# A LayerNorm's inverse root and pairs, moved between half-stages of an FFN kernel

**Profile.** One profiled execution on the slowest core, in us unless ns is written; L12 is line 12 of the kernel. 1 busy time (PEld: TensorE's weight loads), 2 busy tenths in 40 slices (PEclk: granted clock), 3 DMA queues, 4 the chain that ended last, 5 costly groups with the idle time before them and its releaser, 6 DMA issues.

```text
span 4663.3 us, 70619 instructions; the slowest of 8 cores (4641.8 to 4663.3 us)
## 1 busy us (share of the span) xinstructions
PE 4520.6 (97%) x21528; PEld 2054.6 (44%) x21528; DVE 3229.6 (69%) x5581; ACT 1243.6 (27%) x2103; POOL 87.8 (2%) x138
## 2 busy tenths in 40 slices
PE   7998899999999999999999999999999999999999
PEld 3443344444444444444444444544444444444444
DVE  3565567777778775677767867677777786667765
ACT  2011123222222213422222221432222222232222
POOL 1000000000000000000000000000000000000000
PEclk9999999999999999999999999999999999999999
DMA  9667563465755542457575553255756554334644
GB/s 137 145 145 198 141 175 105 165 211 181 210 180 175 192 135 79 149 177 207 176 215 178 173 175 111 69 186 187 206 181 196 179 165 155 107 97 159 196 163 152
DMA packets 258476, 761.72 MB, mean 163 GB/s; under 512 B 21312, under 2 KB 115520, under 8 KB 257600
## 3 DMA queue, kind: packets, MB, share of 16 engines
q10 hardware_dynamic: 94464, 532.19, 34.2%
q1 hardware_dynamic: 132320, 137.97, 10.0%
q0 software_dynamic: 31328, 87.04, 10.0%
HBM read 687.39 MB, written 123.21 MB: 174 GB/s over the span
## 4 chain that ended last, share of the span: by engine, by line
PE 89%; DMA 6%; DVE 2%; issue 1%; ACT 1%; SPq 0%; ACTq 0%; DVEq 0%; POOL 0%; POOLq 0%
PE BANK L881 42%; PE BANK L928 21%; PE BANK L838 14%; PE BANK L1034 5%; PE BANK L851 3%; DMA RNG<-wgu_b 3%; PE BANK L890 3%; DMA RNG<-wgu 1%; DMA XSM<-xb 1%; DMA wgu_b<-RNG 1%; PE BANK L816 1%; PE BANK L829 1%; DMA xb<-XSM 0%; ACT R L1164 0%; SPq L673 0%
## 5 line engine op out<-in xcount | busy, mean ns | idle before, releaser
L881 PE MATMUL BANK<-XN,RNG 128*128 128x512 bf16 x5568 | 1330.5, 381 | 30.9 <-DMA RNG<-wgu_b 29.4
L881 PE MATMUL BANK<-R,RNG 128*128 128x512 bf16 x4176 | 1024.1, 380 | 23.0 <-DVE BANK L1528 20.5
L881 PEld LDWEIGHTS BANK<-XN,RNG 128*128 128x128 bf16 x5568 | 543.3, 98 | 705.2 <-issue 64.3
L838 PE MATMUL BANK<-XN,RNG 128*128 128x512 bf16 x3072 | 674.1, 379 | 0.0
L928 PE MATMUL BANK<-WD,H 128*128 128x512 bf16 x2784 | 641.4, 380 | 18.1 <-ACT R L1164 8.4
L881 PEld LDWEIGHTS BANK<-R,RNG 128*128 128x128 bf16 x4176 | 405.1, 98 | 532.2 <-issue 55.9
L928 PE MATMUL BANK<-WD,R 128*128 128x512 bf16 x2088 | 486.8, 380 | 24.6 <-DVE R L1596 23.2
L838 PEld LDWEIGHTS BANK<-XN,RNG 128*128 128x128 bf16 x3072 | 297.8, 98 | 347.6
L1115 ACT ACTIVATE R<-BANK 128x512 f32<-128x512 f32 x348 | 207.8, 597 | 901.2 <-PE BANK L881 901.1
L928 PEld LDWEIGHTS BANK<-WD,H 128*128 128x128 bf16 x2784 | 270.7, 98 | 356.0 <-issue 36.3
L1528 DVE TENSOR_TENSOR BANK<-BANK,R 128x512 f32<-128x512 f32 x348 | 242.1, 696 | 201.5 <-PE BANK L881 197.2
(11 more groups left out here) (98 smaller groups left out, 3098.0 us busy)
## 6 DMA issues: line engine op xcount, KB each, us to landing
RNG<-wgu_b ACTq DMA_DIRECT2D x348, 896.0 KB, 6.6
WD<-wd_b ACTq DMA_DIRECT2D x196, 768.0 KB, 8.5
xb<-XSM SPq DMA_DIRECT2D x76, 512.0 KB, 3.8
XSM<-xb SPq DMA_DIRECT2D x304, 128.0 KB, 6.4
o<-X POOLq DMA_DIRECT2D x30, 1024.0 KB, 7.3
RNG<-wvq_b ACTq DMA_DIRECT2D x56, 512.0 KB, 4.0
wgu_b<-RNG SPq DMA_DIRECT2D x24, 896.0 KB, 8.1
RNG<-wgu POOLq DMA_DIRECT2D x36, 512.0 KB, 11.5
```

The source lines that it names most:

```text
L838: mm = t.matmul(out, w[:, 128 * k:128 * (k + 1)], XN[u][:, T * k + 512 * g:T * k + 512 * (g + 1)], start=(k == 0), stop=(k == KC - 1))
L881: mm = t.matmul(out, w[:, 128 * k:128 * (k + 1)], x, start=(k == 0 and j in FIRST), stop=(k == 3), skip_group_check=(j not in FIRST))
```

**Starting point.**

| | before |
|---|---|
| time, median of 3 runs | 4667.7 us (lowest 4666.07) |
| span of the profiled execution, slowest core | 4663.3 us |
| span of the profiled execution, fastest core | 4641.8 us |
| TensorE busy | 4520.6 us (97%) |
| VectorE busy | 3229.6 us (69%) |
| ScalarE busy | 1243.6 us (27%) |
| granted TensorE clock, mean per core | 0.992 to 0.995 |
| chain that ended last: PE, DMA, DVE | 89%, 6%, 2% |

**Reference program.**

```python
x = x + 0.5 * ffn(layernorm(x), w_gate, w_up, w_down)
x = x + attn(layernorm(x), Wq, Wv, Wo, Wg, beta, ln_gamma, ln_beta)
x = x + 0.5 * ffn(layernorm(x), w_gate, w_up, w_down)

def layernorm(x):                       # per token, over 1024 features, eps 1e-5
    return (x - mean(x)) / sqrt(var(x) + eps)

def ffn(x, wg, wu, wd):                 # 1024 -> 3072 -> 1024, weights int / 127
    return (silu(x @ wg.T) * (x @ wu.T)) @ wd.T

def attn(x, ...):                       # 16 heads of 64
    state = scan(lam * state + x @ Wv.T)           # along the sequence
    return (layernorm((x @ Wq.T) * state) * silu(x @ Wg.T)) @ Wo.T
```

**Change tried.** It acts where the Strassen form runs and k is 0, 2 or 3 (ten FFN stages: k = 0 of sequences 1 to 3, k = 2 of all four, k = 3 of sequences 0 to 2). Before, the root was at place 2 and the first pair at place 4 of the down part of hs = 0; in the tiles of hs = 1 pairs 1, 2, 3 were normalised at tiles 1, 5, 9 and pairs 0, 1, 2 transposed at 3, 7, 11; pair 3 was transposed at place 0 of the last down part. After, the root and pair 0 come at tile 0 of hs = 1, pairs 1, 2, 3 at tiles 3, 6, 9, and the transposes at tiles 2, 5, 8, 11.

```diff
--- before.py
+++ after.py
@@ -1392,7 +1392,16 @@
                     norm_pair(1, 1, (m - 3) // 2)
                 else:
                     turn_pair(1, 1, 3 if m == NM - 1 else (m - 6) // 2)
-            elif m % 2 == 0 or (s, k) == (SEQS - 1, 3):
+            elif (s, k) == (SEQS - 1, 3):
+                return
+            elif k != 1 and hs:
+                if m == 0:
+                    rstd(MV[u], RS[u], 0, NC)
+                if m % 3 == 0:
+                    norm_pair(l, u, m // 3)
+                elif m % 3 == 2:
+                    turn_pair(l, u, m // 3)
+            elif m % 2 == 0:
                 return
             elif k == 1:
                 if hs == 0:
@@ -1408,13 +1417,8 @@
                         turn_pair(l, 0, 0)
                 elif m < 5:
                     turn_pair(l, 0, 2 + m // 2)
-            elif hs == 0:
-                if m >= 9:
-                    early_moments(s, k, (m - 9) // 2)
-            elif m in (1, 5, 9):
-                norm_pair(l, u, 1 + m // 4)
-            else:
-                turn_pair(l, u, m // 4)
+            elif m >= 9:
+                early_moments(s, k, (m - 9) // 2)
 
         def early_moments(s, k, i):
 
@@ -1450,13 +1454,7 @@
                 if hs == 0:
                     if i < 2:
                         early_moments(s, k, 2 + i)
-                    elif i == 2:
-                        rstd(MV[u], RS[u], 0, NC)
-                    elif i == 4:
-                        norm_pair(l, u, 0)
-                elif i == 0:
-                    turn_pair(l, u, 3)
-                elif i < 4:
+                elif 1 <= i < 4:
                     for q in ((0, 1), (2, 3), (4,))[i - 1]:
                         sum_x(f + 1, l, u, q)
             if k == 0 and hs and i >= 4:
```

**Outcome.** Run time went up by 3.3%.

The changed kernel is slower: ratio 1.0333, 95% interval 1.0297 to 1.0369. Its profiled execution took 4825.5 us and another one 4823.59, against 4667.7 and 4666.07 before. (Times of several runs are compared here over the executions in which both dies ran at their usual clock.) The forecast was 4700 us, a ratio of 1.007, in a range that ended at 4735.

What follows compares the result with a forecast made beforehand. It took TensorE, busy for 97% of the span, to set the time. Ten stages of 4.0 us (tile 2) plus 0.5 (tile 8) minus 1.35 (root) made +32 us: 4700 us, 0.7% slower, range 4660 to 4735.

Steps and rivals of the forecast that it cites:

- Taking the root out of the down part returns 10 x 1.35 us: First down half-stage: the inverse root's twelve small steps idle TensorE 1.34 us; removing them in ten stages returns about 13 us.
- A transpose together with the sums of H (four more VectorE passes on every second tile) just fits in the slack of the seed: Tiles 2 and 8: VectorE needs 7.5 us against TensorE's 6.05 us a tile; the seed's 2.6 us slack just absorbs it.
- Tile 2 waits some 4 us for its pair: Tile 2: transpose due at 2069.2, fetches landing near 2073.5; VectorE, tile 3's seed and TensorE wait some 4 us a stage.
- Tile 8 loses about 0.5 us, since the round there is 11 us as well: Tile 8: 11.2 us available for the same 11 us round of store and fetches, about 0.5 us lost a stage.
- Tiles 5 and 11 have 2 us of slack and lose nothing: Transposes at tiles 5 and 11: 2 us of slack for the exchange, so nothing lost.
- The sum has no term for TensorE's clock: The forecast's total over ten stages: ten times (4.0 + 0.5 - 1.35) = +32 us, for tile 2, tile 8 and the root.
- The forecast's other side: Tile 2's exchange: if fetches land in 2.6 us, the wait costs under 1 us a stage, leaving about 4658 us.

**Why the prediction was wrong.**

The main cause is a transfer that comes back too late. A pair (two chunks of 128 tokens of the next half, for its LayerNorm) is normalised by VectorE, stored to DRAM, fetched back and transposed by VectorE. The change gives each of the four pairs of a stage two tiles for this way (a tile is 6.05 us of TensorE; that leaves 10 to 11 us for store and fetches, and 6.3 us for the first pair, which waits for the root). Beside the weight loads the way takes longer: 11.4 to 13.8 us for the first pair, and 16.4 to 24.3 us for the third in the eight stages where it comes late. VectorE works in order and waits for it ahead of the transpose. The seed of the next product, the VectorE instruction that TensorE needs next, comes later by as much, and TensorE stalls two times a stage, some 136 us in all, with 42 us of low clock behind the stalls. With the transposes reading the normalised pair itself, and so not waiting for the fetch, the kernel took 4646.1 us, where the changed kernel takes 4825.5 and the kernel before 4667.7. With the weight loads of these stages cut to a seventh or a sixth, the time was 0.9956 of the kernel before, where the changed kernel has 1.0333.

Point by point:

- *Taking the root out of the down part returns 10 x 1.35 us.* Right. Ten stalls of 1.34 to 1.69 us, 14.1 us together, are gone; the idle time at those down products fell from 24.6 to 9.2 us, and to 10.5 us in a kernel that moves the root and keeps the old distances between store and transpose. Over the whole kernel that version's ratio was 0.9989 (0.9958 to 1.0020): 13 us of 4660 are at the edge of what the runs can tell.
- *A transpose together with the sums of H (four more VectorE passes on every second tile) just fits in the slack of the seed.* Right, and it leaves next to nothing over: a wait of 5.56 us of VectorE was a stall of 5.50 us. With the exchange unawaited, tiles 2 and 8 were as full and did not stall.
- *Tile 2 waits some 4 us for its pair.* The mechanism held, the size was low: 5.0 to 7.4 us, 6.2 in the mean. The forecast's own terms, a store of 3.3 us, 1.8 to issue the fetches and 6.0 until the last lands, make 11.1 us and a wait of 4.6, not 4. The way took 11.9 us in the stage shown, 2.3 of them to issue the fetches, and 11.4 to 13.8 over the ten stages.
- *Tile 8 loses about 0.5 us, since the round there is 11 us as well.* This step failed, and it is the largest single miss. Pair 2 took 18.5 us in the stage shown: 5.6 to store, 2.7 to issue the fetches, 10.3 more until the last one had landed. The forecast took one store (3.3 us, at tile 1) and one set of fetches (6.0 us, at tile 3) for every round. The trace of the kernel before had slower ones at its tiles 7 to 9: fetches that landed after 8.6 us and a store that took 9.3 (lines below the list). Eight stalls of 5.5 to 13.2 us, 60 us together, stand where ten of 0.5 were counted.
- *Tiles 5 and 11 have 2 us of slack and lose nothing.* For tile 5 the outcome was right by luck, not by its slack: pair 1 was in time because tile 2 had stalled just before it, and then its exchange took 7.6 us in the stage shown. With only the root and pair 0 put back, tile 2 was free of stalls, tile 5 stalled in all ten stages (4.3 to 11.3 us), and the kernel still took 4829 us. Behind tile 11 the step was wrong in two stages of the changed kernel, where pair 3 came late (waits of 10.6 and 11.3 us, 6 to 7 of them felt by TensorE at the start of the down part).
- *The sum has no term for TensorE's clock.* This step failed too: a term of 42 us was put at nothing. The 20 stalls of about 5 us and more each left the granted clock at 1.2 GHz for the matmuls behind them, which cost 1.7 and 2.8 us for the two measured singly and about 41 us in all; with the stalls taken away TensorE's busy time was back (4515.4 us, where the changed kernel has 4562.6). The Trainium skill, "TensorE: Matmul & The Clock Gate", section "HAM oscillation — how this bites in real kernels", describes this pattern, waits for DMA after which the array starts again at half speed; the trace agrees (granted clock 0.53 over the 6 us behind a stall of 7.42 us, 1.00 in the next 6). The kernel before has a few such stretches too, but hardly any in these stages.

The exchange in the kernel before, 2098 to 2115 us (KB each, median us to landing):

```profile
XSM<-xb SPq DMA_DIRECT2D x4, 128.0 KB, 8.6
xb<-XSM SPq DMA_DIRECT2D x1, 512.0 KB, 9.3
```

With the measured terms the sum is -15 (root) + 62 (tile 2) + 60 (tile 8) + 14 (start of the down part) + 42 (clock) = +163 us, where the spans differ by 161.

The forecast's other side, fetches as quick as in the quiet down half-stage and a small gain, is what happened with the weight loads cut short. The late pair's fetches, issued by SyncE, landed 10.3 us after the last issue beside ScalarE's weight loads, over an exchange with a DMA share of 0.94; with those loads cut short fetches landed after 2.6 us. The Trainium skill, "DMA: Bandwidth & Descriptors", section "Issuing engines are not separate DMA queues", says that DMAs of the sync and the scalar engine end up on the same 16 DMA engines and interleave; the traces agree.

**What to carry to other kernels.**

When a piece is moved, look not only at the engine time at its new place but at the distance between the start of a transfer and the instruction that waits for it, with the transfer's time taken from the busiest stretch it will run in, and not from a quieter one. An engine that works in order and has no slack left passes such a wait on in full (5.56 us became 5.50 here), and the stall has a second price in TensorE's clock. And where transfers compete with loads that only a stall lets up, removing one late transfer can make the next one late. What helped here was to issue the store ahead of the wait for the pair before it, as the kernel before does: with pairs 2 and 3 normalised two tiles earlier, every stall but that of the first pair was gone.

**What the runs showed of the hardware.**

The same exchange, a store of 512 KB to DRAM and four fetches of 128 KB that wait for it, took 7.6 us with the weight loads cut short, and 7.6 and 6.9 us behind a stall of TensorE at a DMA share of 0.60 and 0.55. Beside the weight loads it took 11.9 us at a share of 0.84 and 18.5 us at 0.94. In most stages late and timely exchanges alternated, and the alternation moved by one pair when the first was started earlier. Where no instruction waited for the exchange there were no stalls and no alternation: the four exchanges of a stage took 14.5, 17.7, 18.9 and 18.4 us.
